# Low-rank adapter and gated feed-forward on 8 cores: k 0 and 1 of all base blocks first, plain fp32 for routing and the low-rank part, filler matmuls in the head

**Trace summary.** One profiled execution on the slowest core, in us unless ns is written; L12 is line 12 of the kernel. 1 busy time (PEld: TensorE's weight loads), 2 busy tenths in 40 slices (PEclk: granted clock), 3 DMA queues, 4 the chain that ended last, 5 costly groups with the idle time before them and its releaser, 6 DMA issues.

```text
span 195.2 us, 3670 instructions; the slowest of 8 cores (192.5 to 195.2 us)
## 1 busy us (share of the span) xinstructions
PE 185.3 (95%) x1599; PEld 165.0 (85%) x1599; DVE 72.9 (37%) x171; ACT 41.4 (21%) x78; POOL 2.6 (1%) x19
## 2 busy tenths in 40 slices
PE   7299998998999999999999999999999999999993
PEld 2179998996888888888888888888888888888882
DVE  0149397976312313123132231584735200111101
ACT  3147182108101011010010100554422000000000
POOL 0010000000000000000000000000000000000000
PEclk9759999999999999999999999999999999999999
DMA  4999999910789989999998542000000000000000
GB/s 60 230 292 258 297 307 346 314 60 0 194 266 293 249 289 288 276 288 281 257 304 271 199 122 97 0 0 3 0 0 3 27 27 30 27 27 3 29 27 27
DMA packets 10239, 29.62 MB, mean 152 GB/s; under 512 B 1392, under 2 KB 2928, under 8 KB 10224
## 3 DMA queue, kind: packets, MB, share of 16 engines
q1 hardware_dynamic: 10224, 29.40, 50.2%
HBM read 28.34 MB, written 1.05 MB: 151 GB/s over the span
## 4 chain that ended last, share of the span: by engine, by line
PE 89%; DMA 4%; DVE 4%; issue 0%; ACT 0%; SPq 0%; DVEq 0%
PE banks L325 50%; PE banks L344 25%; DMA w_raw<-W 4%; PE banks L280 3%; PE banks L287 2%; PE banks L289 2%; PE banks L290 2%; PE banks L263 1%; DVE w_lo L416 1%; PE banks L307 1%; PE banks L265 1%; PE banks L309 0%; PE banks L308 0%; DVE y L531 0%; DVE o_sb L576 0%
## 5 line engine op out<-in xcount | busy, mean ns | idle before, releaser
L325 PE MATMUL banks<-y,gu_ring 128*128 128x256 f16 x896 | 98.1, 273 | 1.1 <-DVE y L531 1.1
L325 PEld LDWEIGHTS banks<-y,gu_ring 128*128 128x128 f16 x896 | 87.5, 98 | 11.7 <-issue 1.3
L344 PE MATMUL banks<-h,wd 128*128 128x256 f16 x448 | 49.1, 273 | 0.0
L344 PEld LDWEIGHTS banks<-h,wd 128*128 128x128 f16 x448 | 43.8, 98 | 5.1
L537 DVE SCALAR_TENSOR_TENSOR hf<-banks,y_sc,sg 128x256 f32<-128x256 f32 x28 | 13.5, 483 | 61.2 <-ACT sg L689 61.2
L689 ACT ACTIVATE sg<-banks,y_sc 128x256 f32<-128x256 f32 x28 | 13.2, 472 | 72.9 <-PE banks L325 72.9
L287 PE MATMUL banks<-xs,w_hi 128*128 128x256 f32 x56 | 16.3, 291 | 0.6 <-DVE w_lo L416 0.6
L289 PE MATMUL banks<-xs,w_hi 128*128 128x256 f32 x56 | 15.8, 283 | 0.0
L290 PE MATMUL banks<-xs,w_lo 128*128 128x256 f32 x56 | 15.8, 283 | 0.0
L570 DVE SCALAR_TENSOR_TENSOR o_sb<-banks,h_sc,x_raw 128x256 f32<-128x256 f32 x8 | 3.9, 483 | 29.3 <-PE banks L344 29.3
L287 PEld LDWEIGHTS banks<-xs,w_hi 128*128 128x128 f32 x56 | 10.7, 191 | 0.8 <-DVE w_lo L416 0.8
(11 more groups left out here) (84 smaller groups left out, 69.2 us busy)
## 6 DMA issues: line engine op xcount, KB each, us to landing
gu_ring<-Wgu SPq DMA_DIRECT2D x28, 512.0 KB, 7.2
wd<-Wd SPq DMA_DIRECT2D x8, 896.0 KB, 9.0
w_raw<-W SPq DMA_DIRECT2D x14, 256.0 KB, 10.7
x_raw<-xT SPq DMA_DIRECT2D x4, 256.0 KB, 8.1
outT<-o_sb SPq DMA_DIRECT2D x8, 128.0 KB, 1.9
w_raw<-W SPq DMA_DIRECT2D x4, 128.0 KB, 8.1
a_raw<-AT SPq DMA_DIRECT2D x2, 256.0 KB, 8.1
bt_raw<-BT SPq DMA_DIRECT2D x1, 512.0 KB, 11.9
```

What stands on the lines that cost most here:

```text
L325: mm = MM(bank[:, s * T:(s + 1) * T], w[:, s, k, :], y[:, k, part], start=(at == 0 and part == 1), stop=(k == KC - 1 and part == 0), skip_ ...
L344: mm = MM(bank, wd[:, o, m, :], h[:, m, part], start=(m == ms[0] and part == 1), stop=(m == ms[-1] and part == 0))
```

**Old kernel.**

- time, median of 3 runs: 196.83 us (195.81 to 196.93)
- profiled execution, its own time: 196.97 us
- span of the slowest core (core 2): 195.2 us
- spans of all cores 0 to 7: 193.0, 192.5, 195.2, 194.9, 193.2, 193.9, 194.9, 192.6 us
- their mean granted clock, share of 2.4 GHz: 0.991, 0.997, 0.983, 0.991, 0.989, 0.991, 0.991, 1.0
- core 2, busy: TensorE / VectorE / ScalarE: 185.3 / 72.9 / 41.4 us
- core 2, TensorE waits for y ahead of gate/up: 1.1 us

**Computes.**

```python
base = jnp.einsum('btd,od->bto', x, W)                     # 1024 x 1024, fp32
logits = jnp.einsum('btd,ed->bte', x, Wr) + bias           # 8 experts, bias 5.0 at the language's own
topw, topi = jax.lax.top_k(logits, 2)
weights = jax.nn.softmax(topw, axis=-1)
gates = jnp.sum(jax.nn.one_hot(topi, E) * weights[..., None], axis=-2)
h = jnp.einsum('btd,erd->bter', x, A)                      # 8 experts x rank 16
y = base + 2.0 * jnp.einsum('bter,bte,eor->bto', h, gates, B)
out = x + W_down @ (silu(W_gate @ y) * (W_up @ y))         # M = 3584, weights fp16
```

**Modification.**

- W's first pieces are k 0 and 1 of every block o: four single ones, then two for two blocks each; then come k 2 and 3 in four pieces of two blocks each. The second pair of x is loaded after five pieces of W in place of two. The upper half of k stays eight pieces. The four direct pieces are k 0 and 1 of blocks 0 to 3 (before: k 0 to 3 of blocks 0 and 1).
- Routing reads x and A as they arrive, in plain fp32, one matmul for each k and token block (before: two in fp32r, with the roundings and remainders of A and Wr). The low-rank part takes one plain fp32 matmul for each block (before: three in fp32r, with rounding and remainder of B and of the turned values).
- Fillers: 12 at the start (before: 13), then 3, 3, 1 and 1 behind the four direct pieces, and 4 ahead of gate/up. They write bank 1 (before: bank 7).
- The order of the roundings and remainders on ScalarE and VectorE follows.

```diff
@@ -40,11 +40,13 @@
 X_PAIRS = 4
 A_CUTS = (0, 4, 8)
 SEEN_Y = 6
-QUARTERED = 2
+SINGLE = 4
 GU_SLOTS = 8
 TAIL = 6
-WARM = 13
+WARM = 12
 DIRECT = 4
+HOLD = (3, 3, 1, 1)
+TURNOVER = 4
...
-    PIECES = [(o, 0, quarter) for o in range(QUARTERED)] + [(o, quarter, half) for o in range(QUARTERED)]
-    PIECES += [(o, 0, half) for o in range(QUARTERED, OC)] + [(o, half, KC) for o in range(OC)]
+    PIECES = [(o, o + 1, 0, quarter) for o in range(SINGLE)] + [(o, o + 2, 0, quarter) for o in range(SINGLE, OC, 2)]
+    PIECES += [(o, o + 2, quarter, half) for o in range(0, OC, 2)] + [(o, o + 1, half, KC) for o in range(OC)]
     EARLY = len(PIECES) - OC
     Y_ORDER = (0, 2, 1, 3, 4, 5, 6, 7)
...
-        bt_hi = sb("bt_hi", 84, [ER, OC * P], F32R)
-        bt_lo = sb("bt_lo", 88, [ER, OC * P], F32R)
-        a_raw = sb("a_raw", 169, [P, KC, ER], F32)
         wr_raw = sb("wr_raw", 173, [P, KC, E], F32)
         hg = sb("hg", 100, [P, TT, ER], F32)
-        hgT = sb("hgT", 101, [ER, 2, T], F32R)
+        hgT = sb("hgT", 101, [ER, T], F32)
         w_hi = sb("w_hi", 104, [P, OC, KC, P], F32R)
-        ar = sb("ar", 160, [P, KC, 2, RC], F32R)
+        ar = sb("ar", 160, [P, KC, RC], F32)
         idle = sb("idle", 178, [P, BANK], F16)
-        rl = sb("rl", 179, [P, TT, RC], F32)
...
-                sp.dma_start(a_raw[:, ks], AT[:, ks]).then_inc(d_a[i], 16)
+                sp.dma_start(ar[:, ks, 0:ER], AT[:, ks]).then_inc(d_a[i], 16)

             def load_w(i):
-                o, k0, k1 = PIECES[i]
-                sp.dma_start(w_raw[:, o, k0:k1], W[o, :, k0:k1]).then_inc(d_w[i], 16)
+                o0, o1, k0, k1 = PIECES[i]
+                sp.dma_start(w_raw[:, o0:o1, k0:k1],
+                             W[o0:o1, :, k0:k1].rearrange("o p k c -> p o k c")).then_inc(d_w[i], 16)

             load_x(0)
-            load_w(0)
-            load_w(1)
+            for i in range(5):
+                load_w(i)
             load_x(1)
-            for i in range(2, 6):
+            for i in range(5, 8):
                 load_w(i)
             load_a(0)
             sp.dma_start(wr_raw[:], WrT).then_inc(d_wr, 16)
-            load_w(6)
+            load_w(8)
             load_x(2)
             load_x(3)
             load_a(1)
             sp.dma_start(ids_sb[:], ids.broadcast_to([P, 1])).then_inc(d_ids, 16)
-            for i in range(7, EARLY + 4):
+            for i in range(9, EARLY + 5):
                 load_w(i)
             sp.dma_start(bt_raw[:], BT).then_inc(d_bt, 16)
-            for i in range(EARLY + 4, len(PIECES)):
+            for i in range(EARLY + 5, len(PIECES)):
                 load_w(i)

...
-            def flat(ap):
-                return ap.rearrange("p a t -> p (a t)")
-
             def warm(count):

                 for _ in range(count):
-                    MM(banks[:, BANKS - 1, :], idle[:, 0:P], idle[:], start=True, stop=True)
+                    MM(banks[:, 1, :], idle[:, 0:P], idle[:], start=True, stop=True)

             def route(part):

-                pe.wait_ge(s_arlo, part + 2)
-                pe.wait_ge(s_xlo, X_PAIRS // 2 * (part + 1))
+                pe.wait_ge(d_a[part], 16)
+                pe.wait_ge(s_wr, 1)
                 for k in range(A_CUTS[part], A_CUTS[part + 1]):
+                    if k % 2 == 0:
+                        pe.wait_ge(d_x[k // 2], 16)
                     for t in range(TT):
                         at = slice(t * P, (t + 1) * P)
-                        MM(banks[:, t, 0:2 * RC], xs[:, k, 0, at], flat(ar[:, k]), start=(k == 0), stop=False,
-                           skip_group_check=True)
-                        mm = MM(banks[:, t, 0:RC], xs[:, k, 1, at], ar[:, k, 0], start=False, stop=(k == KC - 1),
-                                skip_group_check=True)
+                        mm = MM(banks[:, t, 0:RC], x_raw[:, k, at], ar[:, k], start=(k == 0), stop=(k == KC - 1))
                 if part:
                     mm.then_inc(s_route, 1)

-            def base(i, ks=None):
-
-                o, k0, k1 = PIECES[i]
+            def base(i):
+
+                o0, o1, k0, k1 = PIECES[i]
+                if i < DIRECT:
+                    pe.wait_ge(d_w[i], 16)
+                    pe.wait_ge(d_x[k0 // 2], 16)
+                else:
+                    pe.wait_ge(s_wlo, i - DIRECT + 1)
+                    if k1 <= half:
+                        pe.wait_ge(s_xlo, (k1 + 1) // 2)
+                for o in range(o0, o1):
+                    mm = (exact if i < DIRECT else split)(o, k0, k1)
+                return mm
+
+            def exact(o, k0, k1):
+                first = k0 == 0 and (o >= 4 or o % 2 == 0)
+                for k in range(k0, k1):
+                    mm = MM(y_at(o), w_raw[:, o, k, :], x_raw[:, k], start=(first and k == 0), stop=False,
+                            skip_group_check=True)
+                return mm
+
+            def split(o, k0, k1):
                 out = y_at(o)
                 first = k0 == 0 and (o >= 4 or o % 2 == 0)
-                if i < DIRECT:
-
-                    pe.wait_ge(d_w[i], 16)
-                    pe.wait_ge(d_x[k0 // 2], 16)
-                    for k in range(k0, k1):
-                        MM(out, w_raw[:, o, k, :], x_raw[:, k], start=(first and k == 0), stop=False,
-                           skip_group_check=True)
-                    return None
-                pe.wait_ge(s_wlo, i - DIRECT + 1)
-                if k1 <= half:
-                    pe.wait_ge(s_xlo, (k1 + 1) // 2)
-                for k in (ks or range(k0, k1)):
+                for k in range(k0, k1):
                     MM(out, w_hi[:, o, k, :], xs[:, k, 0], start=(first and k == 0), stop=False,
                        skip_group_check=True)
                     MM(out, w_hi[:, o, k, :], xs[:, k, 1], start=False, stop=False, skip_group_check=True)
@@ -300,13 +301,10 @@

             def lora(o):
                 if o == 0:
-                    pe.wait_ge(s_htl, 1)
-                    pe.wait_ge(s_btlo, 1)
-                out = y_at(o)
-                at = slice(o * P, (o + 1) * P)
-                MM(out, bt_hi[:, at], hgT[:, 0], start=False, stop=False, skip_group_check=True)
-                MM(out, bt_hi[:, at], hgT[:, 1], start=False, stop=False, skip_group_check=True)
-                MM(out, bt_lo[:, at], hgT[:, 0], start=False, stop=True, skip_group_check=True).then_inc(s_y, 1)
+                    pe.wait_ge(s_ht, 1)
+                    pe.wait_ge(d_bt, 16)
+                MM(y_at(o), bt_raw[:, o * P:(o + 1) * P], hgT[:], start=False, stop=True,
+                   skip_group_check=True).then_inc(s_y, 1)

             def gate_up(m):
                 pe.wait_ge(d_gu[m % GU_SLOTS], 16 * (m // GU_SLOTS + 1))
...
@@ -347,19 +345,17 @@

             pe.wait_ge(s_idle, 1)
             warm(WARM)
-            for i in range(6):
+            for i in range(8):
                 base(i)
+                if i < len(HOLD):
+                    warm(HOLD[i])
             route(0)
-            base(6)
+            base(8)
             route(1)
-            for i in range(7, EARLY):
-                mm = base(i)
-            mm.then_inc(s_half, 1)
-            base(EARLY)
-            base(EARLY + 1)
-            base(EARLY + 2, range(half, half + quarter))
+            base(EARLY - 1).then_inc(s_half, 1)
+            for o in range(3):
+                base(EARLY + o)
             turn()
-            base(EARLY + 2, range(half + quarter, KC))
             base(EARLY + 3)
             for o in range(4):
                 lora(o)
@@ -369,6 +365,7 @@
                     pe.wait_ge(s_halfmax, 1)
                 base(EARLY + o)
                 lora(o)
+            warm(TURNOVER)
             for m in range(MC):
                 gate_up(m)
...
             def w_low(i):
-                o, k0, k1 = PIECES[i]
+                o0, o1, k0, k1 = PIECES[i]
                 dve.wait_ge(s_whi, i - DIRECT + 1)
-                V.tensor_tensor(w_lo[:, o, k0:k1], w_raw[:, o, k0:k1], w_hi[:, o, k0:k1].bitcast(F32),
+                V.tensor_tensor(w_lo[:, o0:o1, k0:k1], w_raw[:, o0:o1, k0:k1], w_hi[:, o0:o1, k0:k1].bitcast(F32),
                                 ALU.subtract).then_inc(s_wlo, 1)
...
@@ -433,6 +415,7 @@

             def b_max():

+                dve.wait_ge(d_bt, 16)
                 V.tensor_reduce(b_part[:], bt_raw[:, SEEN_Y * P:OC * P], AX.X, ALU.max,
                                 apply_absolute_value=True).then_inc(s_bmax, 1)
...
-                dve.wait_ge(s_rl, 1)
-                step(V.tensor_tensor(logit[:], banks[:, 0:TT, ER:RC], rl[:, :, ER:RC], ALU.add))
-                step(V.tensor_tensor(logit[:], logit[:], bias[:].unsqueeze(1).broadcast_to([P, TT, E]), ALU.add))
+                dve.wait_ge(s_route, 1)
+                step(V.tensor_tensor(logit[:], banks[:, 0:TT, ER:RC], bias[:].unsqueeze(1).broadcast_to([P, TT, E]),
+                                     ALU.add))
                 for t in range(TT):
...
```

(137 more changed lines are left out.)

**Forecast.** TensorE on the slowest core was taken as the bound: 0.9 + 0.5 + 1.8 - 0.6 = 2.6 us more work, nearly cancelled if 2.5 us of half clock come back; 196.7 us predicted, range 194.4 to 199.2.

**After the run.** The kernel now needs 1.1% more time.

The changed kernel takes 198.93 us (median; 198.67 to 199.20) against 196.45 us for the kernel before, run beside it: ratio 1.0114, interval 1.0072 to 1.0156. It is slower by a little over 1%. The profiled execution took 199.12 us; the slowest core is now core 6, with a span of 197.3 us (the spans: 196.3, 192.7, 194.4, 194.6, 196.6, 193.2, 197.3, 195.0). The fastest core hardly moved (192.5 before, 192.7 after); the slow ones moved away from it. Ratios leave out executions more than 1.5% above the fastest of their kernel (216 to 227 us, with a granted clock of 0.86 or less on two cores of a die, and a few near 200 us without that), while medians in us count all.

What follows compares the result with a forecast made beforehand.

Steps and rivals of the forecast that it cites:

- the shorter routing chain on VectorE and ScalarE ends the 0.6 us wait: TensorE's wait behind a remainder of W on VectorE: 0.6 us comes back, about 1.5 us on cores 3 and 6.
- The fillers, counted as 1.8 us of work: Eight head fillers of 512 columns behind the direct pieces: 8 x 0.22 = 1.8 us more at the full clock.
- The four ahead of gate/up very nearly fit, as was said: Four fillers ahead of gate/up: claimed to fit into its 1.1 us wait.
- Late first data with a low clock: Slowest core's head: data again at 9.3 us, clock at 0.50 as long; all 2.6 us stand, 199.4 us; slower 0.25.
- the 2.6 us of the sum: Added work on the late core: 0.9 low-rank + 0.5 routing + 1.8 fillers - 0.6 wait = 2.6 us.
- If the denser head keeps the clock up: Head on the late core: the 2.5 us lost to the half clock come back, sum near zero; somewhat likelier than not.
- The idle time of the other cores between 10 and 14 us: Other cores' direct pieces no longer wait for the second pair of x, which left them 0.6 to 1.7 us idle.
- The low-rank product was put 0.9 us dearer in all: Low-rank part in plain fp32 in place of split products: 8 x 0.11 = 0.9 us more.
- Routing, counted 0.5 us dearer: Routing steps in plain fp32: 0.25 to 0.3 us each against 0.23, about 0.5 us more over 16 steps.

**Why the prediction was wrong: the shorter routing chain starts later and becomes the wait.**

The prediction was 196.7 us, no change, range 194.4 to 199.2. The kernel took 198.93 us against 196.45, slower by 1.1%.

**The main cause is where the routing chain stands.** The change puts 24 of the 64 products of base (one product is one block o by one block k) ahead of routing in place of 16, and in VectorE's program it puts the largest logits behind ten remainders of W in place of five. On the slowest core the last three of these could only start with a transfer that landed at 27.1 us. Routing was done at 24.0 us there, the logits started at 29.6, and TensorE stood 2.4 us ahead of the transposes and then had 3.0 us at the half clock: 3.9 us on that core. With only the logits and gates moved earlier on VectorE and ScalarE the kernel went from 1.0114 to 1.0034 of the time before (1.6 us), and with the head fillers out in both from 1.0104 to 0.9949 (3.1 us). The order of the change alone, without plain fp32 and fillers, made the kernel before slower by 0.9% (1.0088, interval 1.0035 to 1.0141), a part of which was a wait of 0.8 us for the remainder of B on six cores.

**The failed step.** The prediction took 0.6 us off its sum because "the shorter routing chain on VectorE and ScalarE ends the 0.6 us wait (about 1.5 us on cores 3 and 6)". It has no term for a wait ahead of the transposes. The chain is shorter: 3.9 us from the logits to the gated values (29.6 to 33.5) against 6.5 us before on the same core (23.1 to 29.6). Most of that is order again, one remainder of W inside it in place of three and a wait of 0.7 us; plain fp32 by itself takes off 0.7 us (5.1 against 5.8 us with the order of before put back). But the length was judged and not the start. The start moved from 23.1 to 29.6 us, and the work between routing and the transposes shrank from five and a half pieces of base to four. A chain that is 2.6 us shorter and starts 6.5 us later ends 3.9 us later. Both were to be read before the run: the order in the diff, and in the trace of before the long transfer of W in the chain of the two cores with a span of 194.9 us (12.0 us on core 3, 11.4 on core 6). The lines for this, chain of waits of the kernel before on core 6:

```profile
14.08 11.41 DMA w_raw<-W
25.51 0.63 ACT w_hi L662
26.16 0.69 DVE w_lo L416
...
29.61 0.43 DVE hg L492
30.07 0.43 DVE mx L495
30.52 0.70 DVE w_lo L416
31.27 0.39 PE banks L287
```

Already there the chain of the gates waited for a transfer of W; the change put more of them ahead of it.

**The fillers, counted as 1.8 us of work: the size was right, the place was not.** With the chain late, taking the eight out gave nothing measurable (1.0104 against 1.0114), and all eight cores then waited for the gated values in place of five. With the chain early as well, taking them out gave 1.7 us (1.0034 to 0.9949). The four ahead of gate/up very nearly fit, as was said: from the end of the last low-rank product to gate/up it is 0.9 us with them, 0.7 us with the new order and no fillers, and 1.3 us before. Two paths ended close together, and a cost on the second one shows only once the first is out of the way. The same holds for the whole change: with the early chain and no head fillers it is 0.5% faster than the kernel before.

**Late first data with a low clock, named as the strongest way to the slow side at 199.4 us, happened, but on other cores than the slowest.** Core 0 started at 9.5 us, had 0.50 from 10 to 14 us, and ended at 196.3. From its first direct matmul to gate/up it took 36.5 us, where the late core of before (core 2) took 35.5: 1.0 us more, and not the 2.6 us of the sum. The slowest, core 6, started at 6.8 us with the clock at 1.00. That the total came near the figure for that way is luck and no support for it.

**"If the denser head keeps the clock up" came true on one late core of four.** In the profiled executions six of eight cores had a granted clock below 0.9 between 10 and 14 us before, and three after (0, 3 and 7). Of the four cores with late first data (8.4 to 9.5 us), the ones that the term was for, only core 5 kept the full clock. Over the executions in the ratios and all cores the mean granted clock was 0.9936 with the change, against 0.9926 and 0.9945 in two series of the kernel before. With the head fillers out it was 0.9900; with the early chain it was 0.9934 with the fillers and 0.9933 without. And cores 4 and 6 now lost the clock at 34 us instead.

The idle time of the other cores between 10 and 14 us was put down to the second pair of x. In the trace of before x was there first: the waits ended with a piece of W (on core 3 at 10.67 us, x at 10.38) or, on cores 0, 1 and 7, with a remainder of W.

**Plain fp32.** The low-rank product was put 0.9 us dearer in all; the trace has 0.43 against 0.36 us for each of eight, 0.6 us. The page "FP8 and Floating Point Precision" of the Trainium skill, section "TensorE Precision Notes", gives true fp32 four passes through the array; four of the 0.109 us steps of this kernel's fp16 matmuls of the same width (98.0 us for 896) would be 0.44 us as an estimate by that page, and the measured 0.43 agrees. Routing, counted 0.5 us dearer, takes 5.0 us from its first to its last matmul, one piece of base between, and took 5.1 us before, so this term was nothing.

**What stays open.** With the order of before put back, plain fp32 and fillers kept, the kernel was still at 1.0049, and at 1.0040 without the head fillers. The dearer low-rank product is 0.3%; what the rest is was not settled. The fillers seem to cost in this order too: in one trace each, of two late cores with the same low clock (0.50, 0.50 and 0.65 in the three stretches of 2 us from 10 us on), one took 36.6 us from its first direct matmul to gate/up with fillers and the other 34.9 without. With no fillers the mean span of a core fell from 194.5 to 193.8 us, but that of the slowest only from 196.6 to 196.4: the cores drew apart. In the one trace without them the slowest core was an early one that waited 5.6 us for W and its remainders. Why W comes late there is open. The changed kernel moves the same bytes in more packets (11,775 against 10,239); half of the added 1,536 are the new pieces of W and half are A, now loaded straight into routing's tile (the order of before with plain fp32 has 11,007, and so has the new order in split fp32r). Neither was tried alone.

**What to carry to other kernels.**

When a change makes a side chain shorter, write down when the chain starts and when its result is wanted before the saving is counted: each instruction ahead of it in its engine's program, and the transfer that one waits for, is part of its path. Fillers and other work of the matmul engine are free only while another path ends later; judge them with that path repaired, not in the kernel that hides them. With eight cores read all of them: here two kinds of slow core stood 1 us apart, each with its own cause.

**What the runs showed of the hardware.**

A short wait of TensorE in the middle of dense work can bring the half clock with it. On core 6 the 2.4 us wait, from 31.6 to 34.05 us, was followed by granted clocks of 0.50 and 0.76 in the next two stretches, a further 1.5 us; core 4 shows the same after its 2.4 us (0.50 and 0.66). The length of the wait does not settle it: with the head fillers out one core waited 2.2 us at this place and fell to 0.50, and another waited 2.1 us and stayed at 1.00. Waits of 0.3 us, with the logits earlier, left it at 1.00, and core 2 with 1.7 us stayed at full clock through that part too (its mean granted clock is 0.998). The page "TensorE: Matmul & The Clock Gate" of the Trainium skill, section "What's actually happening", says that "the default state is throttled, and activity releases the throttle"; the traces of cores 4 and 6 agree: 0.50 in the stretch behind the idle one, and 1.00 again from 38 us on, with TensorE busy all the while.

When the first W can be used differs by 3 us from core to core and from execution to execution (first direct matmul between 6.1 and 9.5 us in the two kernels' traces), and the late cores change places: core 2 was late before and core 0 after, with the same first two transfers. A forecast from the one slowest core of a trace takes such a draw for a property of the core.
